# An NF4 quantizer that takes two bounds per accumulation through 8-bit whole numbers, with its steps placed anew

**Profile.** How to read it: one execution, slowest core, us unless ns; L and a number is a source line. 1 busy time by engine, 2 the same in 40 slices (tenths; PEclk the granted TensorE clock), 3 DMA queues, 4 the chain that set the end, 5 groups by cost and what they waited for, 6 DMA issues and landing times.

```text
span 1022.8 us, 11457 instructions
## 1 busy us (share of the span) xinstructions
PE 923.6 (90%) x4260; PEld 453.3 (44%) x4260; DVE 696.6 (68%) x943; ACT 536.0 (52%) x669; POOL 331.1 (32%) x199
## 2 busy tenths in 40 slices
PE   7989788998999899989987898796797999999996
PEld 4555433443454344444453554343343444444442
DVE  1576579999999889999958887598994231131145
ACT  4546736676686578658734567386673022112210
POOL 0652322246444736363365200332332022012100
PEclk9998998999999999999997999897988999999998
DMA  9920430000010000100000000000000000100101
GB/s 355 416 118 1 198 136 1 29 1 28 1 57 1 29 29 29 58 29 28 2 1 29 1 1 1 29 1 29 1 1 1 1 0 1 42 1 1 42 11 72
DMA packets 9991, 46.23 MB, mean 45 GB/s; under 512 B 1488, under 2 KB 2256, under 8 KB 7120
## 3 DMA queue, kind: packets, MB, share of 16 engines
q1 hardware_dynamic: 9360, 44.46, 11.5%
q10 hardware_dynamic: 576, 1.05, 0.3%
HBM read 41.31 MB, written 4.19 MB: 44 GB/s over the span
## 4 chain that ended last, share of the span: by engine, by line
PE 40%; DVE 26%; DVEq 13%; ACT 7%; issue 5%; POOL 4%; DMA 2%; SPq 2%; POOLq 0%; ACTq 0%
PE bank L1067 11%; DVE big L1277 10%; DVEq L1278 10%; PE bank L932 9%; PE bank L943 9%; DVE sring L1262 3%; ACT big L604 3%; PE bank L1022 3%; POOL x_nat L483 2%; DVE stats L1177 2%; PE bank L804 2%; DMA sc_bc<-dsc_in 2%; ACT x_nat L585 2%; PE bank L856 1%; PE bank L886 1%
## 5 line engine op out<-in xcount | busy, mean ns | idle before, releaser
L1277 DVE SCALAR_TENSOR_TENSOR big<-big 128x1408 f32<-128x1408 bf16 x168 | 307.6, 1831 | 17.1 <-ACT big L604 13.8
L604 ACT ACTIVATE big<-big 128x1408 bf16<-128x1408 f32 x180 | 243.7, 1367 | 27.1 <-DVE big L1277 16.8
L943 PE MATMUL bank<-x_reg,big 128*128 128x512 f16 x1040 | 246.4, 384 | 5.3 <-ACT sring L612 5.3
L932 PE MATMUL bank<-x_reg,big 128*128 128x512 f16 x1040 | 247.4, 385 | 4.0 <-issue 2.0
L459 POOL TENSOR_TENSOR attn<-sring,attn 128x512 f16<-128x512 f32 x64 | 108.7, 1698 | 200.2 <-ACT attn L620 200.2
L932 PEld LDWEIGHTS bank<-x_reg,big 128*128 128x128 fp8e4 (+1 forms) x1040 | 103.1, 99 | 132.8 <-issue 14.0
L943 PEld LDWEIGHTS bank<-x_reg,big 128*128 128x128 fp8e4 (+1 forms) x1040 | 102.6, 99 | 131.0 <-ACT sring L612 7.2
L1262 DVE SCALAR_TENSOR_TENSOR sring<-bank,u_sc,sring 128x512 f32<-128x512 f32 x108 | 80.5, 745 | 112.2 <-PE bank L943 101.8
L1022 PE MATMUL bank<-big,attn 128*128 128x512 fp8e4 x512 | 128.7, 397 | 0.7 <-DVE attn L1352 0.7
L612 ACT ACTIVATE sring<-bank,g_sc 128x512 f32<-128x512 f32 x108 | 73.1, 677 | 102.3 <-PE bank L932 99.9
L518 POOL TENSOR_TENSOR attn<-sring,attn 128x512 f16<-128x512 f32 x24 | 31.7, 1323 | 192.0 <-ACT attn L634 192.0
(11 more groups left out here) (135 smaller groups left out, 963.5 us busy)
## 6 DMA issues: line engine op xcount, KB each, us to landing
big<-w_in SPq DMA_DIRECT2D x20, 704.0 KB, 4.2
big<-gate_T_in SPq DMA_DIRECT2D x4, 1024.0 KB, 11.8
big<-up_T_in SPq DMA_DIRECT2D x4, 1024.0 KB, 21.9
x_nat<-x_nat_in SPq DMA_DIRECT2D x4, 1024.0 KB, 22.2
big<-down_T_in SPq DMA_DIRECT2D x4, 1024.0 KB, 19.9
x_reg<-x_T_in SPq DMA_DIRECT2D x3, 1024.0 KB, 19.7
out<-x_nat SPq DMA_DIRECT2D x3, 1024.0 KB, 3.9
attn<-w_in SPq DMA_DIRECT2D x4, 704.0 KB, 4.8
```

The lines of the kernel that those rows point to most:

```text
L604: act.activation(nrel[m % 2], nraw[s % 2], ACT.Relu, scale=BIG, bias=-BIG * float(BOUNDS[k])).then_inc(nf.rel, 1)
L932: m = pe.matmul(gate_ps(n)[:, :], w, x, start=(i == 0), stop=(i == len(ops[0]) - 1))
L943: m = pe.matmul(up_ps(n)[:, :], w, x, start=(i == 0), stop=(i == len(ops[1]) - 1))
L1277: STT(out=acc, in0=r, scalar=float(STEPS[k]), in1=acc, op0=ALU.min, op1=ALU.add).then_inc(nf.stt, 1)
```

**Timings so far.**

- time, median of 3 runs: 1029.48 us (1027.56 to 1029.69)
- time of the profiled execution: 1024.6 us
- its span in the trace: 1022.8 us
- PE (TensorE) busy: 923.6 us (90%)
- DVE (VectorE) busy: 696.6 us (68%)
- ACT (ScalarE) busy: 536.0 us (52%)
- POOL (GpSimd) busy: 331.1 us (32%)
- mean granted TensorE clock: 0.956 of full speed

**Computes.**

```python
x = layernorm(x + attn0(x)); x = layernorm(x + ffn_ternary(x))
x = layernorm(x + attn1(x)); x = layernorm(x + ffn_nf4(x))

def nf4_quant_dequant(w):                  # w1, w2: 1376 x 512, w3: 512 x 1376
    flat = w.reshape(-1, 64)
    absmax = max(abs(flat), axis=1)
    normalized = flat / absmax
    bounds = (NF4_CODE[:-1] + NF4_CODE[1:]) * 0.5          # 15 bounds
    idx = searchsorted(bounds, normalized)
    return (NF4_CODE[idx] * absmax).reshape(w.shape)

h = silu(x @ dq1.T) * (x @ dq2.T);  out = h @ dq3.T
```

**Change tried.** A stripe takes 8 steps in place of 15: one step for a single bound, in the old form, and seven steps for two bounds each. For two bounds, the normalized value is first mapped to a line on which both bounds lie between whole numbers, and written as unsigned 8-bit, so that it rounds and saturates to 0, 1, 2 or more (`whole`). ScalarE does this for four pairs of a stripe and GpSimd for three. A Relu on ScalarE turns this number into a height with a kink (`height`), now in f32, and VectorE adds it to the sum or subtracts it from the sum with a plain tensor-tensor instruction. Ten stripes (80 steps) are placed evenly in the first FFN, none in the second attention, and two (16 steps) in tiles 4 to 15 of the second FFN. The transposes, loads and buffers follow from a plan that is worked out from this placement; some transposes of the first FFN now stand between gate and up.

```diff
-SHARE0 = [2, 1, 2, 2, 1, 1, 2, 2, 2, 2, 3, 2, 2, 2, 2, 2]
-FIRST = 3
-SHARE_A = [5, 3, 3, 3]
-SHARE1 = [3, 3, 0, 0, 0] + [3] * 15
-W3_AT = {5: 0, 11: 1, 16: 2, 21: 3}
+PAIRS = [(0, 1), (2, 3), (4, 5), (6, 7), (9, 10), (11, 12), (13, 14)]
+NQ = 1 + len(PAIRS)
+def pair(q):
+    i, j = PAIRS[q - 1]
+    bi, bj, hi, hj = (float(v) for v in (BOUNDS[i], BOUNDS[j], STEPS[i], STEPS[j]))
+    s = 1.0 / (bj - bi)
+    if i < ONE:
+        return s, 0.5 - s * bi, -hi, hi + hj, -1
+    return -s, 0.5 + s * bj, -hj, hi + hj, 1
+STRIPES0 = 10
+CUM0 = [max(0, NQ * STRIPES0 * (n - 2) // (N0 - 3)) for n in range(N0)]
+CUM1 = [NQ * STRIPES0 + min(2 * NQ, max(0, 2 * NQ * (n - 3) // 12)) for n in range(N1)]
+W3_AT = {2: 0, 3: 1, DONE_AT[10][1] + 2: 2, DONE_AT[11][1] + 2: 3}
...
+            def whole(m):                                   # GpSimd
+                s, q = divmod(m, NQ)
+                scale, offset, _, _, _ = pair(q)
+                pool.wait_ge(nf.xn, s + 1)
+                wait(pool, nf.rel, m - 1 if q > 2 else m - 3)
+                pool.tensor_scalar(t_pool[tile_of(m)[0]], nraw[s % 2], scale, offset, ALU.mult, ALU.add).then_inc(nf.tp, 1)
+            def quantizer(phase, n):
+                for s in range(NSTR + 4):
+                    if FIRST_AT[s] == (phase, n + 2):
+                        norm(s)
+                last = len((CUM0, CUM1)[phase]) - 1
+                for m in steps_at(phase, min(n + 1, last)) if n < last else ():
+                    if m % NQ in (2, 4, 6):
+                        whole(m)
+                for s in range(NSTR + 4):
+                    if DONE_AT[s] == (phase, n - 1):
+                        dequant(s)
...
-            def relus(m0, n):                               # ScalarE
-                for m in range(m0, m0 + n):
-                    s, k = divmod(m, NB)
-                    if k == 0:
-                        act.wait_ge(nf.xn, s + 1)
-                    wait(act, nf.stt, m - 1)
-                    act.activation(nrel[m % 2], nraw[s % 2], ACT.Relu, scale=BIG,
-                                   bias=-BIG * float(BOUNDS[k])).then_inc(nf.rel, 1)
+            def whole(m):
+                s, q = divmod(m, NQ)
+                scale, offset, _, _, _ = pair(q)
+                act.wait_ge(nf.xn, s + 1)
+                wait(act, nf.rel, m - 1)
+                act.activation(t_act[tile_of(m)[0]], nraw[s % 2], ACT.Relu, scale=scale, bias=offset).then_inc(nf.ta, 1)
+            def height(m):
+                s, q = divmod(m, NQ)
+                phase = tile_of(m)[0]
+                wait(act, nf.stt, m - 1)
+                if q == 0:
+                    act.wait_ge(nf.xn, s + 1)
+                    act.activation(one_rise[phase][m % 2], nraw[s % 2], ACT.Relu, scale=BIG,
+                                   bias=-BIG * float(BOUNDS[ONE])).then_inc(nf.rel, 1)
+                    return
+                _, _, factor, both, _ = pair(q)
+                if q % 2:
+                    act.wait_ge(nf.ta, 4 * s + q // 2 + 1)
+                else:
+                    act.wait_ge(nf.tp, 3 * s + q // 2)
+                t = (t_pool, t_act)[q % 2][phase]
+                act.activation(rise[phase][m % 2], t, ACT.Relu, scale=factor, bias=both).then_inc(nf.rel, 1)
+            def heights(steps):
+                for m in steps:
+                    if (m + 1) % NQ % 2:
+                        whole(m + 1)
+                    height(m)
...
                 silu(0, n)                                  # ScalarE, first FFN
-                relus(m0, early)
-                (transposed groups at fixed j)
+                t_hi_groups(0, n, 0)
+                heights(steps[:1])
+                t_hi_groups(0, n, 1)
                 hi0(n)
-                relus(m0 + early, steps - early)
+                heights(steps[1:])
...
+            act.wait_ge(nf.stt, NQ * STRIPES0)              # before the second attention
             q_evac(1, 0)
...
-            relus(m0, 4)                                    # second attention, batch 0
-            relus(m0 + 4, SHARE_A[0] - 4)
-                relus(steps_before(1, b, 0), SHARE_A[b])    # batches 1 to 3
-            relus(steps_before(2, 0, 0), SHARE1[0] + SHARE1[1])
...
                 def ffn0():                                 # TensorE
-                    gate_up(0, n)
-                    (transposes at fixed j)
+                    gate_up(0, n, lambda: t_groups(0, n, 0))
+                    t_groups(0, n, 1)
                     down0(n - 2)
...
                     if q == 0:                              # VectorE, one step
-                        TS(acc, r, float(STEPS[0]), float(NF4[0]), ALU.min, ALU.add).then_inc(nf.stt, 1)
+                        TS(acc, one_rise[phase][m % 2], float(STEPS[ONE]), float(NF4[ONE]), ALU.min, ALU.add).then_inc(nf.stt, 1)
                     else:
-                        STT(out=acc, in0=r, scalar=float(STEPS[k]), in1=acc, op0=ALU.min, op1=ALU.add).then_inc(nf.stt, 1)
+                        TTo(acc, acc, rise[phase][m % 2], ALU.subtract if pair(q)[4] < 0 else ALU.add).then_inc(nf.stt, 1)
                     dve.drain()
```

More of the change, by code:

```diff
@@ L11 @@
 I32 = mybir.dt.int32
+U8 = mybir.dt.uint8
 ALU = mybir.AluOpType
@@ L54 @@
 STEPS = NF4[1:] - NF4[:-1]
-NB = len(BOUNDS)
 BIG = 2.0 ** 60
-SHARE0 = [2, 1, 2, 2, 1, 1, 2, 2, 2, 2, 3, 2, 2, 2, 2, 2]
-FIRST = 3
-SECOND = 11
-SHARE_A = [5, 3, 3, 3]
-SHARE1 = [3, 3, 0, 0, 0] + [3] * 15
-W3_AT = {5: 0, 11: 1, 16: 2, 21: 3}
[L70 to L84, removed]
@@ L87, in t_stripe @@
[L87 to L102, removed]
-GROUPS = ((0, 4), (4, 4), (8, NT1 - 8))
+ONE = 8
+PAIRS = [(0, 1), (2, 3), (4, 5), (6, 7), (9, 10), (11, 12), (13, 14)]
[7 more added lines that the diff above has]
+    return -s, 0.5 + s * bj, -hj, hi + hj, 1
@@ new lines, with steps_at, tile_of @@
+STRIPES0 = 10
+CUM0 = [max(0, NQ * STRIPES0 * (n - 2) // (N0 - 3)) for n in range(N0)]
+CUM1 = [NQ * STRIPES0 + min(2 * NQ, max(0, 2 * NQ * (n - 3) // 12)) for n in range(N1)]
+def steps_at(phase, n):
+    cum, before = ((CUM0, 0), (CUM1, NQ * STRIPES0))[phase]
+    return range(cum[n - 1] if n else before, cum[n])
+def tile_of(m):
+    phase = int(m >= NQ * STRIPES0)
+    return phase, next(n for n, c in enumerate((CUM0, CUM1)[phase]) if c > m)
+FIRST_AT = [tile_of(NQ * s) for s in range(12)]
@@ new lines @@
+DONE_AT = [tile_of(NQ * s + NQ - 1) for s in range(12)]
+GROUPS = ((0, 4), (4, 4), (8, NT1 - 8))
+W3_AT = {2: 0, 3: 1, DONE_AT[10][1] + 2: 2, DONE_AT[11][1] + 2: 3}
+ROWS_AT = 10
+T_PLAN = sorted([(0, DONE_AT[s][1] + 2 + g, 0, "w", s, g) for s in range(NSTR) for g in range(3)]
+                + [(0, NT0 * b + 8 + kt, 1, "x", b - 1 if b else B - 1, kt) for b in range(B) for kt in range(KT)]
+                + [(1, 5 + kt, 1, "x", B - 1, kt) for kt in range(KT)] + [(1, ROWS_AT, 1, "rows", 0, 0)])
@@ L106, in build, with groups_at @@
+T_OF_W = {(g[4], g[5]): i for i, g in enumerate(T_PLAN) if g[3] == "w"}
+T_OF_X = {(g[0], g[4], g[5]): i for i, g in enumerate(T_PLAN) if g[3] == "x"}
+T_ROWS = len(T_PLAN) - 1
+T_FIRST1 = next(i for i, g in enumerate(T_PLAN) if g[0] == 1)
+def groups_at(phase, n, place):
+    return [(i, g) for i, g in enumerate(T_PLAN) if g[:3] == (phase, n, place)]
 def build(nc, io):
@@ L173, in build @@
         nacc_end = view(big, 23040, 32)
-        nrel = [view(big, 23072 + 704 * i, 704, BF16) for i in range(2)]
-        mdiag = [rc[:, 0:P], view(attn, 1536, P), view(attn, 1664, P)]
+        mdiag = [rc[:, 0:P], view(attn, 2112, P), view(attn, 2240, P)]
+        rise = [[view(big, 23072, STRIPE), reg] for reg in (view(attn, 0, STRIPE), view(w_reg, 0, STRIPE))]
+        one_rise = [[view(big, 23072, 704, BF16), reg] for reg in (view(attn, 0, 704, BF16), view(w_reg, 0, 704, BF16))]
+        t_act = [view(attn, 1408, 352, U8), view(attn, 5632, 352, U8)]
+        t_pool = [view(attn, 1760, 352, U8), view(attn, 6144, 352, U8)]
         w3h = view(big, 0, 2816, F16).rearrange("p (k f) -> p k f", k=NT1)
@@ L187, in build @@
         xs = view(attn, 4608, 2048)
-        wraw1 = view(attn, 0, 1536)
-        am3 = view(attn, 0, STRIPE)
+        wraw1 = view(big, 15872, 1536)
+        am3 = view(big, 16000, STRIPE)
         ytmp = view(attn, 5632, 512)
@@ L204, in hidden1 @@
                 reg, at = x_reg, 512 * j
-            elif j < 9:
-                reg, at = w_reg, 512 * (j - 4)
-            elif j == 9:
+            elif j < 6:
+                reg, at = w_reg, 1536 + 512 * (j - 4)
+            elif j == 6:
                 reg, at = big, 5632
+            elif j == 7:
+                reg, at = attn, 6144
             else:
-                reg, at = attn, 6144
+                reg, at = w_reg, 512 * (j - 8)
             return view(reg, at, 256, F16), view(reg, at + 256, 256, F16)
@@ L323, in __init__ @@
                 self.xn = sem(tag + "_xn")
+                self.ta = sem(tag + "_ta")
+                self.tp = sem(tag + "_tp")
                 self.rel = sem(tag + "_rel")
```

(173 more changed lines are left out.)

**Outcome.** Slower: a run takes 0.59% more time than it did.

| | before | after |
|---|---|---|
| time, median | 1026.62 us (10 runs) | 1032.78 us (10 runs, 1030.34 to 1034.57) |
| span of the profiled execution | 1022.8 us | 1028.5 us |
| DVE busy | 696.6 us | 545.3 us |
| ACT busy | 536.0 us | 489.0 us |
| POOL busy | 331.1 us | 376.2 us |

The ratio is 1.0059, 95% interval 1.0039 to 1.0079: the kernel became slower by 0.6%, with 151 us less work on VectorE.

What follows compares the result with a forecast made beforehand. VectorE's quantizer steps were taken to bound the second attention's end and second FFN's start, TensorE and VectorE together the first FFN. Gains of about 20, 14 and 16 us make 50, less 5 for new waits: 984 us, range 955 to 1014.

Steps and rivals of the forecast that it cites:

- The second attention and the start of the second FFN give back 34 us: Gain forecast on the path: 14 us in the second attention and about 20 us at the start of the second FFN.
- the 14 us forecast: Second attention: 170 matmuls from 600 to 650 us, at 0.21 us each, leave 14 us lost, taken as gain.
- 33 of 20: Start of the second FFN: about 20 of the 29 us lost from 650 to 780 us were forecast as gain.
- the forecast's reason: Quantizer steps on VectorE bound the end of the second attention and the start of the second FFN.
- The costs of the instructions: Accumulations on VectorE at 1.83 us, Relu-like ScalarE instructions at 1.37 us, GpSimd conversions at 1.4 to 2.4 us each.
- The first FFN gains 16 us: First FFN: 80 steps for 115, 64 us less VectorE work, of which about 16 us lie on the path.
- new waits between engines cost 5 us: Deduction of 5 us from the forecast gain for new waits between GpSimd, ScalarE and VectorE.
- The slower ending that was foreseen: First FFN: 80 steps wait about 0.7 us at one 8-bit buffer, TensorE loses 56 us, about 1050 us; slower, chance 0.08.

**Why the prediction was wrong.**

The forecast was 984 us, from 50 us gained and 5 us lost; the kernel took 1032.8 us, 6 us more than before. The main cause: the change asks for each finished stripe one tile too early. In the first FFN of the kernel before, a stripe's transposes on TensorE stood two tiles behind GpSimd's scaling back of it, and behind up; the new plan puts the scaling back in the tile behind the stripe's last step, after that tile's low part and a conversion, and the transposes in the very next tile, between gate and up. TensorE runs ahead of GpSimd by the chain product, high part, low part, so it arrived first every time: eight waits of 3.7 to 9.2 us, 43.6 us in all, with none for this in the first FFN before. Moving the transposes one tile later, with nothing else changed, took the wait to 5.1 us and the time from 1032.8 to 989.7 us.

Point by point:

- **The second attention and the start of the second FFN give back 34 us: borne out in sum, and a little small.** They gave 41 us, but split otherwise: the attention gave 8 of the 14 us forecast, the second FFN 33 of 20. The 14 us were read too large: they count each of 170 matmuls from 600 to 650 us at 0.21 us, but 38 of these are f32 matmuls of 512 columns, of which eight follow each other in 3.43 us (0.43 us each) in the trace of the kernel before; with that, an estimate of the time lost there is 9 us. TensorE's listed waits in the second FFN fell from 32.8 to 7.9 us. That fits the forecast's reason, that the steps on VectorE set the pace there, but the change also moved the transposes of w3 and of the last stripe of w1 and w2, and no run changed the number of steps alone.
- **The costs of the instructions: right.** The plain add took 1.84 to 1.88 us, like the 1.83 us of the instruction it replaced, so VectorE's work fell by the number of steps alone; GpSimd's conversion took 1.79 us, inside 1.4 to 2.4.
- **The first FFN gains 16 us, and new waits between engines cost 5 us: this is the step that failed.** The stage lost 47 us. The forecast counted the work taken off VectorE, without reading in the diff where the transposes now stood against the scaling back. TensorE's listed waits there rose from 30.0 to 66.7 us, which with the 11.2 us of slower matmuls (next point) comes to 47.9 us. What such a wait costs could be read from the kernel before: its second FFN asks for the stripes of w3 between gate and up too, and TensorE waited there twice for GpSimd's scaling back (L478; total us, times, longest):

```profile
PE bank L1051 <- POOL big L478: 11.3, 2, 5.7
```

- **The clock makes such a wait dearer.** Behind the eight waits up's eight matmuls took 3.03, 3.42, 3.62, 3.32, 2.82, 3.10, 3.62 and 3.42 us, against 1.89 us elsewhere: 11.2 us more in sum. Behind one of them, a wait of 5.48 us, the granted clock was 0.54 of full speed.
- **The lost time in the first FFN was not all the quantizer's.** So the 16 us were not there for the taking as the plan stood. Even with the transposes later and the conversions on ScalarE, where the kernel took 981.2 us, the first FFN ended at 511.3 us, against 507.5 us before. In the kernel before, by the starts of the silu instructions, tiles 23 to 35 already ran at 5.4 us each, near the 5.2 us that 24 matmuls of 0.216 us need, while tiles 19 to 23 and 35 to 39, each the fourth to the seventh tile of a batch of 16, took 7.2 and 7.3 us each. That VectorE is 88% busy in the stage did not make it the limit of most tiles. Of the 30.0 us that TensorE waits there before, 13.5 us are for VectorE's copy of a stripe's low part out of the one bank of the transposes. With both edits the listed waits are 33.5 us, and this one is 17.9 us. Why it stays with less work on VectorE is open.
- **The slower ending that was foreseen named the wrong wait.** It had each of 80 steps wait 0.7 us at an 8-bit buffer. The waits were eight, one for a stripe, at the scaling back. Putting the scaling back ahead of the conversions in GpSimd's order, with all work kept, took the time to 1014.3 us; taking all conversions off GpSimd took it to 1005.6 us and left 30.2 us of the wait. So the conversions on GpSimd are a second, smaller cause: with the transposes one tile later as well, taking them off brought the time from 989.7 to 981.2 us, 8.4 us.

With most of the wait gone, at 989.7 us, the forecast of 984 us is missed by only 6 us. That is luck: by the trace these 989.7 us come from 42 us of gain behind the first FFN and 7 us of loss in it, not from the sum as it was written.

**What to carry to other kernels.**

When a schedule is worked out anew, count for every hand-over between engines how far the consumer's order runs ahead of the producer's, in tiles, and compare it with the old schedule; a smaller distance is a cost even if every engine has less work. A producer that shares an in-order engine with other work is ready only behind that work, and if the consumer is the engine that sets the pace, one tile of slack can be worth more than all the work saved: here 43 us, against 41 us that the saved work and the new places gave behind the first FFN. Look in the profile of the kernel before for the same hand-over elsewhere; it may already show what being early costs. Sort out which tiles of a stage really run below the pace of the limiting engine before a gain is put down for the whole stage.

**What the runs showed of the hardware.**

GpSimd and VectorE hold each other up when both work on large tiles in SBUF. From the timeline of the kernel after: a conversion alone, an add of VectorE alone, and two conversions beside instructions of VectorE with two inputs from SBUF.

```profile
232.83 1.36 POOL L499 TENSOR_SCALAR attn<-big 128x1408 uint8<-128x1408 f32 x1
...
245.43 1.61 DVE L1303 TENSOR_TENSOR big<-big 128x1408 f32<-128x1408 f32 x1
...
250.11 2.54 DVE L1367 SCALAR_TENSOR_TENSOR w_reg<-big,fac,w_reg 128x1536 f16<-128x1536 f32 x1
251.12 2.75 POOL L499 TENSOR_SCALAR attn<-big 128x1408 uint8<-128x1408 f32 x1
...
256.42 2.54 POOL L472 TENSOR_TENSOR attn<-sring,attn 128x512 f16<-128x512 f32 x1
...
258.03 2.40 DVE L1303 TENSOR_TENSOR big<-big,attn 128x1408 f32<-128x1408 f32 x1
259.04 2.62 POOL L499 TENSOR_SCALAR attn<-big 128x1408 uint8<-128x1408 f32 x1
```

The conversion takes 1.36 us alone and 2.62 to 2.75 us beside VectorE, and VectorE's add takes 1.61 us alone and 2.40 us beside GpSimd's low part (L472), which was under way when it started. In these rows the later one looks as if it waited for the earlier: both conversions end 1.2 us behind the end of VectorE's instruction (252.65 and 260.43), and the add ends 1.5 us behind the end of the low part (258.96), each near its time alone. So the mean of a group mixes two prices, and work moved to GpSimd is paid for on VectorE too.

The Trainium skill, "GPSIMD Engine Reference", "Key points", names this: GpSimd shares its SBUF interfaces with VectorE, in contention with instructions of VectorE that have two SBUF inputs. The rows above agree.
